# Attention on one core: where ScalarE's side work sits in a software pipeline, and which engine issues the output stores

**Profile.** The page is one execution under the profiler, slowest core; times in us unless marked ns, Lnnn a source line. Parts: engine busy times, 40 slices in busy tenths (PEclk is TensorE's granted clock), DMA queues, the critical chain, the costliest instruction groups (busy, mean ns, idle before and its releaser), DMA issues. The chain is left out here.

```text
span 1250.7 us, 25719 instructions
## 1 busy us (share of the span) xinstructions
PE 1075.9 (86%) x10392; PEld 569.9 (46%) x10392; DVE 922.9 (74%) x1225; ACT 659.8 (53%) x1110; POOL 871.0 (70%) x812
## 2 busy tenths in 40 slices
PE   0299999999894699899999999999988599899998
PEld 0177777777673123333333333333333245455553
DVE  3789999999763798788888888888872585544344
ACT  1555555455442066566666676666666233346345
POOL 0467776777583499889998888988899006937900
PEclk9899999999997599999999999999998899899999
DMA  9725243332644545526171726254100599875661
GB/s 306 243 81 161 75 124 114 107 90 74 140 107 103 110 77 133 105 58 114 51 120 35 127 61 111 60 92 75 39 19 17 177 367 295 266 236 156 194 211 54
DMA packets 137757, 158.99 MB, mean 127 GB/s; under 512 B 17852, under 2 KB 85708, under 8 KB 137640
## 3 DMA queue, kind: packets, MB, share of 16 engines
q1 hardware_dynamic: 113448, 119.37, 39.8%
q10 hardware_dynamic: 15648, 28.81, 6.7%
q0 software_dynamic: 8544, 9.18, 2.8%
HBM read 106.48 MB, written 52.89 MB: 127 GB/s over the span
## 5 line engine op out<-in xcount | busy, mean ns | idle before, releaser
L1109 POOL TENSOR_TENSOR a_pl<-a_prob 128x512 bf16<-128x512 f32 x416 | 442.1, 1093 | 38.4 <-ACT a_prob L1060 37.9
L1013 DVE TENSOR_REDUCE a_negmax<-a_row 128x1 f32<-128x512 f32 x512 | 330.0, 705 | 71.2 <-PE a_row L940 70.0
L1060 ACT ACTIVATE a_prob<-a_col 128x512 f32<-128x512 f32 x512 | 288.4, 596 | 151.6 <-PE a_col L961 144.6
L710 POOL TENSOR_TENSOR f_yl<-f_y,f_yh 128x768 bf16<-128x768 f32 x80 | 132.9, 1681 | 95.2 <-ACT f_yh L657 95.2
L657 ACT ACTIVATE f_yh<-f_y 128x768 bf16<-128x768 f32 x80 | 67.4, 844 | 138.4 <-DVE f_y L548 120.3
L450 PE MATMUL f_acc<-f_wh,f_xh 128*32 128x384 bf16 x1280 | 110.1, 332 | 28.1 <-DVE f_wl L538 26.1
L1024 DVE TENSOR_TENSOR a_pl<-a_prob 128x512 bf16<-128x512 f32 x96 | 116.2, 1210 | 20.6 <-ACT a_prob L1060 20.6
L940 PE MATMUL a_row<-k,q 96*128 96x512 bf16 x256 | 106.2, 422 | 22.2 <-PEq L202 15.0
L961 PE MATMUL a_col<-a_q,a_k 98*128 98x512 bf16 x256 | 98.4, 393 | 30.4 <-ACT a_prob L1060 26.4
L961 PE MATMUL a_col<-q,k 98*128 98x512 bf16 x256 | 99.6, 389 | 22.2 <-ACT a_prob L1060 20.7
L714 POOL TENSOR_TENSOR f_straight<-f_straight,f_turned 128x832 f32<-128x832 f32 x40 | 107.2, 2680 | 7.9 <-DVE f_turned L565 7.9
(11 more groups left out here) (156 smaller groups left out, 2185.4 us busy)
## 6 DMA issues: line engine op xcount, KB each, us to landing
X<-b_x ACTq DMA_DIRECT2D x16, 526.0 KB, 8.2
q<-in_x SPq DMA_DIRECT2D x8, 1024.0 KB, 7.7
a_v<-V SPq DMA_DIRECT2D x16, 512.0 KB, 4.3
Z<-a_z ACTq DMA_DIRECT2D x32, 256.0 KB, 2.0
b_z<-Z SPq DMA_DIRECT2D x16, 512.0 KB, 10.9
b_x<-in_x SPq DMA_DIRECT2D x32, 256.0 KB, 10.0
b_res<-X SPq DMA_DIRECT2D x38, 208.0 KB
out<-b_y ACTq DMA_DIRECT2D x38, 208.0 KB
```

The costliest lines, as they stand in the source:

```text
L710: nc.gpsimd.tensor_tensor(yl[half][n % 2][:], y[half][:], yh[half][n % 2][:], ALU.subtract).then_inc(yl_done, 1)
L1013: nc.vector.reduce_max(negmax[n % PAIR][:, 0, t:t + 1], row[step % ROWS][:], AX.X, negate=True).then_inc(max_done, 1)
L1060: nc.scalar.activation(prob[sets_done % RING][:, t % QUAD, :], col[step % 2][:], ACT.Exp).then_inc(exp_done, 1)
L1109: nc.gpsimd.tensor_tensor(pl[p][:, r, :], prob[p][:, r, :], ph[p][:, r, :], ALU.subtract).then_inc(lo_pool, 1)
```

**Old kernel.**

- median of 3 runs: 1253.46 us (1249.54 to 1255.03)
- profiled execution: 1252.62 us, span 1250.7 us
- TensorE busy: 1075.9 us (86%)
- VectorE busy: 922.9 us (74%)
- ScalarE busy: 659.8 us (53%)
- GpSimd busy: 871.0 us (70%)
- low parts on GpSimd, L1109: x416, mean 1093 ns
- row maxima, L1013: x512, mean 705 ns
- exponentials, L1060: x512, mean 596 ns
- V to bf16, L1044: mean 1047 ns
- output copies, L1078: mean 683 ns
- maxima copies, L1048: mean 570 ns

**Reference program.**

```python
qk = einsum('bceqd,bcekd->bceqk', q, k) / sqrt(h)      # 512 x 512 per head
a = softmax(qk, axis=-1)
o = einsum('bceqk,bcekd->bceqd', a, v)
...
return _conv(_mcl(o, Wo, bo), o_conv_w, o_conv_b, 0)   # _mcl: per channel, 256 x 256 times 256 x 512
```

**Modification.** The turning of the maxima begins 3 steps later and the exponentials 4 steps later. The V conversion is 3 instead of 2 steps ahead of the first exponential, the projections begin one step later behind KEEP + 16, and the two output copies stand 4 instead of 5 steps apart. Counted from the steps in which a mixing stands, the copy of the maxima, the V conversion, the logarithm and both output copies now all lie one step behind one. The stores of the output leave ScalarE's queue; SyncE issues them between its loads.

```diff
--- before.py
+++ after.py
@@ -830,11 +830,11 @@
 
 
         SPLIT = STEPS
-        TURN = SPLIT + 3
-        EXP = TURN + 7
+        TURN = SPLIT + 6
+        EXP = TURN + 8
         MIX = EXP + 3 * QUAD
         KEEP = MIX + QUAD * (QT - 1) + 1
-        TAIL = KEEP + QUAD * QT + 3
+        TAIL = KEEP + QUAD * (QT + 1)
         PARTS = 2
         PART = W // PARTS
         assert TURN + STEPS < TAIL and TAIL + 2 * (QT + 1) < TURN + 2 * STEPS
@@ -863,8 +863,8 @@
         def units(first, emit):
             return [(STEPS * n + first, lambda n=n: emit(n)) for n in range(UNITS)]
 
-        def tails(first, emit):
-            return [(STEPS * n + first + (QT + 1) * j, lambda n=n, j=j: emit(n, j)) for n in range(UNITS) for j in range(FH)]
+        def tails_kept(first, emit):
+            return [(STEPS * n + first + QT * j, lambda n=n, j=j: emit(n, j)) for n in range(UNITS) for j in range(FH)]
 
         def tail_parts(first, emit):
             return [(STEPS * n + first + (QT + 1) * j + QT // PARTS * part, lambda n=n, j=j, part=part: emit(n, j, part))
@@ -893,20 +893,21 @@
                 sp.dma_start(wo[m][:], T["w_o"][CHANNELS * i + m].rearrange("(h p) f -> p h f", p=P)).then_inc(wo_in[m], 16)
                 sp.dma_start(bo[m][:], T["b_o"][CHANNELS * i + m]).then_inc(wo_in[m], 16)
 
+            def store_z(n, j):
+                sp.wait_ge(out_kept, FH * n + j + 1)
+                sp.dma_start(Z[entry(n), j * P:(j + 1) * P, channel(n)], z[j][:]).then_inc(z_stored[j], 16)
+
             def load(i):
-                n = PAIR * i
-                if i:
-                    load_qk(i, 0, 0)
-                load_v(n)
-                if i:
-                    load_qk(i, 0, 1)
-                load_v(n + 1)
-                load_qk(i, 1, 0)
-                load_v(n + 2)
-                load_qk(i, 1, 1)
-                load_wo(i, 0)
-                load_v(n + 3)
-                load_wo(i, 1)
+                for r, (s, part) in enumerate(((0, 0), (0, 1), (1, 0), (1, 1))):
+                    n = PAIR * i + r
+                    if i or s:
+                        load_qk(i, s, part)
+                    if n >= PAIR:
+                        for j in range(FH):
+                            store_z(n - PAIR, j)
+                    if r >= CHANNELS:
+                        load_wo(i, r - CHANNELS)
+                    load_v(n)
 
             load(0)
 
@@ -926,6 +927,11 @@
             sp.dma_start(centre[:], T["centre"]).then_inc(mixing_in, 16)
             for i in range(1, C // CHANNELS):
                 load(i)
+            for n in range(UNITS - PAIR, UNITS):
+                for j in range(FH):
+                    store_z(n, j)
+            for j in range(FH):
+                sp.wait_ge(z_stored[j], 16 * UNITS)
             sp.wait_ge(mixing_in, 16 * (KR + 2 + 3 + 9 + 3))
 
         @block.tensor
@@ -1077,14 +1083,8 @@
                     act.wait_ge(z_stored[j], 16 * n)
                 nc.scalar.activation(z[j][:], out[:], ACT.Identity, bias=bo[n % CHANNELS][:, j:j + 1]).then_inc(out_kept, 1)
 
-            def store_z(n, j):
-                act.wait_ge(out_kept, FH * n + j + 1)
-                act.dma_start(Z[entry(n), j * P:(j + 1) * P, channel(n)], z[j][:]).then_inc(z_stored[j], 16)
-
-            pipeline(quads(KEEP, log_weight) + units(TURN + 1, keep_max) + units(TURN + 2, load_max) + units(EXP - 2, v_high) + steps(EXP, exp) + quads(KEEP, invert)
-                     + tails(TAIL + QT, keep_out) + tails(TAIL + QT + 1, store_z))
-            for j in range(FH):
-                act.wait_ge(z_stored[j], 16 * UNITS)
+            pipeline(quads(KEEP, log_weight) + units(TURN + 1, keep_max) + units(TURN + 2, load_max) + units(EXP - 3, v_high) + steps(EXP, exp) + quads(KEEP, invert)
+                     + tails_kept(TAIL + QT, keep_out))
 
         @block.gpsimd
         def _(pool):
@@ -1108,7 +1108,7 @@
                 pool.wait_ge(exp_done, step + 1)
                 nc.gpsimd.tensor_tensor(pl[p][:, r, :], prob[p][:, r, :], ph[p][:, r, :], ALU.subtract).then_inc(lo_pool, 1)
 
-            pipeline(units(EXP - 1, v_low) + lows(EXP + 1, low_part, True))
+            pipeline(units(EXP - 2, v_low) + lows(EXP + 1, low_part, True))
```

**Outcome.** The edit cost 0.69% of the run time.

The kernel after takes 1260.99 us (1260.06 to 1262.75), the kernel before 1252.95 us beside it: a ratio of 1.0069, interval 1.0043 to 1.0094. It is 8 us slower, where 6 us faster was forecast. The profiled execution has a span of 1258.8 us against 1250.7 us.

The account below looks back on a forecast made before the run. It took TensorE and ScalarE handing scores through two PSUM tiles to stretch each unit: -0.9 + 0.4 = -0.5 us x 16 = -8 us, with about 2 us for the later start; 1247 us, 8 times in 10 between 1235 and 1259.

Parts of the forecast that it names:

- GpSimd is the busiest engine, but not yet the wall: Repeating unit of 32 steps: GpSimd is busiest of four engines, yet idle about 3 us per unit behind exponentials.
- the V conversion would fit into the gap of a mixing: ScalarE idles 1.11 us while TensorE mixes; the 1.05 us conversion, moved to the step behind a mixing, fits there.
- this saves 0.9 us per unit: V conversion's set of four steps, 4.35 us with a 0.91 us TensorE wait on ScalarE: about -0.9 us per unit.
- both output copies together cost 0.4 us per unit: Copies of 0.68 us each miss the mixing gap and TensorE's second projection waits for the first: together +0.4 us per unit.
- the copy of the maxima moves nothing: It still shares a set with the logarithm and the reciprocal, so it moves nothing in sum.
- the stores on SyncE free nothing: Output stores leaving ScalarE free nothing on the path, as their issue overlapped an exponential.
- the later start costs 2 us: Exponentials starting four steps later lengthen the kernel's filling and draining by about 2 us.
- The two mis-sized terms: Per unit: about -0.9 us for the moved V conversion, +0.4 us for the projections and output copies together.
- a case on the other side: TensorE stands 0.7 us for the first output copy, both copies cost fully: unit 0.2 us longer, about 1259 us; slower 0.2.

**Why the prediction was wrong.**

The main cause of the 8 us is the new place of the output copies (ScalarE copies each half of the projected output out of PSUM). A mixing, in which TensorE multiplies four tiles of exponentials with V, follows every fourth step; the stretch from one to the next is called a set. The first copy stands behind the exponential of the step that follows a mixing. That exponential needs scores which TensorE makes only after the mixing, so ScalarE idles 1.11 us through the mixing and takes the copy too late, and the second projection, two score pairs on, waits 0.61 us for it through the shared PSUM tile. With the projections and copies alone moved, the old kernel takes 1266.37 us against 1252.66; with them alone moved back, the changed kernel takes 1249.71 us; and with only the copies listed ahead of the exponential of their step, it takes 1252.52 us. Its unit falls from 33.75 to 33.03 us with that. A second cost kept the gain of the V conversion from making up for the copies: a collision of GpSimd and VectorE, worth 0.69 us per unit in the changed kernel. The forecast missed a unit by 1.05 us (0.5 us shorter forecast, 0.55 us longer measured): 0.54 us on the V conversion and 0.48 us on the copies.

- *That GpSimd is the busiest engine, but not yet the wall.* Not the wall: a unit could shrink from 33.20 to 32.84 us. But it isn't the busiest here either: from 500 to 900 us TensorE is busy 362.2 us and GpSimd 359.2 us in the kernel before. Nothing in the sum rests on this.
- *That the V conversion would fit into the gap of a mixing.* Right for its own set of four steps: 4.35 us became 3.41 us.
- *That this saves 0.9 us per unit.* Wrong: with the conversion alone moved a unit is 0.36 us shorter. GpSimd's V low part, which waits for the conversion, now starts ahead of a low part of VectorE, which grows from 0.67 to 2.05 us (2.15 us in the changed kernel), and TensorE waits for row maxima one set later, which takes 3.94 us instead of 3.33. With the V low part put one low part later in the changed kernel, VectorE's takes 1.32 us, the wait is gone, and a unit falls from 33.75 to 33.06 us. The prediction looked at the two engines that waited for each other, and not at GpSimd and VectorE, whose two instructions changed their order with the conversion.
- *That both output copies together cost 0.4 us per unit.* The mechanism was right: the prediction named that neither copy lies in the gap and that the second projection waits for the first copy. The term was mis-sized: measured alone it is 0.88 us per unit. Three sets show where it goes. TensorE makes the two projections in two pieces each. Before, all four pieces stood in two sets (4.89 and 4.81 us) and the third had one copy (3.91 us), 13.61 us in all. With the pieces spread as two, one and one, the sets take 4.81, 4.82 and 4.88 us, 14.51 us in all. The second set lost a piece and is no shorter, as TensorE stands 0.61 us in it for the first copy; the third gained that piece and grew by 0.97 us. With the copies ahead of the exponential in the changed kernel, the second set takes 3.95 us.
- *That the copy of the maxima moves nothing.* It fits: its set, with the logarithm and the reciprocal, takes 4.51 us before and 4.48 us after, although the turning left that set.
- *That the stores on SyncE free nothing.* Right within what the runs resolve: 1259.76 us with them back on ScalarE, against 1260.99 us.
- *That the later start costs 2 us.* It fits: from the first row score to the first exponential the kernel takes 33.50 us instead of 31.23, 2.3 us more. The times agree with it: the changed kernel with the old places of the projections and the old kernel with the V conversion alone moved have the same unit (32.86 and 32.84 us), and the first, whose exponentials start four steps later, takes 3.4 us more. That difference holds the stores and the noise as well.

The two mis-sized terms make up the miss. Forecast was -0.9 + 0.4 = -0.5 us per unit; measured -0.36 + 0.88 = +0.52 us for the two parts made separately, and +0.55 us for the whole. The prediction also named a case on the other side, a unit 0.2 us longer and 1259 us, and gave slower a chance of 0.2. It had the direction and, in the wait for the first copy, the mechanism (0.7 us assumed, 0.61 us measured). That its 1259 us came so close is partly luck: it kept the full 0.9 us for the V conversion, where 0.36 us was measured, and made up for some of that with 1.1 us for the copies, where 0.88 us was measured. And by the measured unit and the measured later start the loss should be about 11 us (8.8 + 2.3), not 8. Part of the difference may be the single wait of 2.9 us for a DMA that the old kernel has in its profiled execution and the changed one has not; how often it occurs was not measured.

**What to carry to other kernels.**

When two engines wait for each other in turn, put side work *ahead* of the instruction that ends the gap, on the same in-order engine, and only if its input is ready by then. Here the first output copy cost nothing in the gap (a set with two projection pieces took 4.81 us with it and 4.89 us without); a set with nothing but the second, behind that instruction, took 3.91 us against 3.33 us for a bare one; and put ahead of it while its projection was not ready, it made its set 5.04 us long instead of 4.86. When an instruction moves, what waits for it on another engine moves too: look in the trace at which of a third engine's instructions it will now run beside. Price each moved part by set and then by unit: the sum of the two parts measured alone gave the whole within 0.03 us per unit.

**What the runs showed of the hardware.**

VectorE's low part, which reads two SBUF tiles, stood until GpSimd's V low part was over: it ended 0.56 us after it, close to the 0.67 us it took where it came first. It works the other way round too. In the kernel with the V low part one place later, VectorE's low part came first:

```profile
607.23 1.32 DVE L1030 TENSOR_TENSOR a_pl<-a_prob 128x512 bf16<-128x512 f32 x1
608.48 3.67 DVE L1019 TENSOR_REDUCE a_negmax<-a_row 128x1 f32<-128x512 f32 x6
```

```profile
607.97 2.58 POOL L1103 TENSOR_TENSOR a_vl<-a_v,a_vh 128x1024 bf16<-128x1024 f32 x1
```

and GpSimd's instruction took 2.58 us instead of 2.13. VectorE's row maxima, which read PSUM, were not held up: six took 3.67 us, 0.61 us each, with the first three inside GpSimd's instruction, and six took the same 3.67 us in the kernel after, where it was already over. The Trainium skill, page "SBUF — State Buffer", section "SBUF: two separate sides", describes the pair of ports that the two engines share as an exclusive lock, which a VectorE instruction with two SBUF inputs also takes against a GpSimd instruction that reads SBUF, and says that "the other fully blocks". By that rule, as an estimate from the trace's 2.13 us, a low part of 0.67 us costs up to 2.13 us more if it meets a V low part, and 1.59 us more if it comes 0.54 us into it; the trace agrees, with 1.48 us more for one that did.
